# A fused transformer sandwich: the first chunk's shared expert moves behind expert 2 in the list of units

## The chip, the core and the metric

The kernel runs on one core of a Trainium2 chip, as one launch. The metric is the device time of a run in microseconds; 830.98 us is the median of three runs. The engines that matter are TensorE (PE, matrix products and transposes), VectorE (DVE), ScalarE (ACT), GpSimd (POOL) and SyncE (SP, which here only issues transfers). Each engine works through its own list of instructions in order, and semaphores tie the lists together.

## The reference, cut to what matters

The input x is 2 sequences of 1024 tokens with 128 channels. Four sublayers follow one another, each of the form x = x + layernorm(sublayer(layernorm(x))): a causal attention with 16 heads, a mixture of experts, a full attention with 16 heads, and a block that picks 64 tokens of each sequence and runs a small transformer on them. The change lies in the mixture of experts:

```
scores = sigmoid(xf @ gate_w.T); sel = top_k(scores + expert_bias, 2)
h  = square(relu((xf * score_of_expert) @ w_up.T))     # 8 experts, hidden 176, bf16
routed = h @ w_down.T
hs = square(relu(xf @ shared_w_up.T))                  # the shared expert, float32
out = sum over the two chosen experts of routed + hs @ shared_w_down.T
```

The kernel computes all 8 experts for all tokens; the score of an expert that a token didn't choose is zero.

## The kernel before, in words

The 2048 tokens are 4 chunks of 512. A chunk's token-columns XNT (128 channels by 512 tokens) are the moving operand of the stage. Expert number u is expert u % 8 of chunk u // 8, so there are 32 expert units, e0 to e31. One passes through the engines like this:

- TensorE spreads the score over the partitions (`spread_score`, L1669); VectorE multiplies XNT by it (`scale_in`, L1272) into one of three buffers xsT.
- TensorE makes the up product in two halves of 88 hidden rows (`do_unit`, L1703); ScalarE applies relu to each half (`read_unit`, L917).
- VectorE squares (`square`, L1280, both halves in one instruction); TensorE makes the down product (`expert_down`, L1736).
- ScalarE (or, for each fourth expert, VectorE at L1289) rounds the result to bf16 (`round_out`, L945), and TensorE adds it to the chunk's sum in bank 7 (`add_up`, L1755).

The shared expert of a chunk (s0 to s3) is a unit of its own. Its up product is in float32 (L1700), its relu is at L912 and writes `hs`, and GpSimd squares it into `hs2` (`shared_square`, L696). Its down product (L1746) is made by TensorE in the middle of the chunk, in `add_up` of the chunk's fifth expert.

The list `UNITS` sets the order. Beside experts and shared experts it holds other small jobs that share three PSUM banks with them: the scores' columns turned (p), normalised tokens turned (x, t), the gate (g), results turned back (b), and the second attention's projections (q, k, v). Each unit has one or two halves. The halves are numbered through the list (`halves_before`), half h goes to bank 1 + h % 3 (`half_bank`), and TensorE waits before half h until ScalarE has read half h - 3 (`unit_read` at least h - 2).

TensorE, ScalarE and VectorE each loop over the positions i of this list. At an expert's position, and only there, the side jobs of its neighbours are done too (`behind`): TensorE does the spread of expert u + 2 before the unit, then the down product of u - 2 and the sum of u - 3; VectorE does the square of u - 1, the scale-in of u + 2 and, for its share, the rounding of u - 2; ScalarE does the rounding of u - 2 after the unit's read. At the position of a shared expert nothing but the unit itself happens. Some further work is tied to positions by number: ScalarE norms the first sublayer's output for chunk 2 after position 1 and for chunk 3 after position 2 (`norm("post0", 0, ...)`, L776, results in TMP), and the second norm of these chunks, results in XN, after positions 6 and 7. VectorE takes the moments of X for chunk 2 at position 4 and for chunk 3 at position 5 (L999, L1002).

GpSimd has a list of its own order: for chunks 2 and 3 the inverse deviations (`inv_std`: L561, L563, the power at L566, the shift at L570), then the two residual adds X + TMP (L576), then the inverse deviations of the second norm, and only then the square of s0.

```
    for i in range(len(UNITS) + SUM):
        ...
        if i < len(UNITS):
            read_unit(i)
        if i in (1, 2):
            norm("post0", 0, i + 1, ps_tile, TMP)
        if i in (6, 7):
            norm("post0", 1, i - 4, x_tile, XN)
```

Of the kernel before, what the change touches and what calls it, by code (L numbers as in the profile page):

```python
# [226 lines left out]


UNITS = []
for _word in ("e0 e1 s0 e2 e3 p1 e4 e5 e6 x2 e7 x3 e8 g2 e9 g3 s1 e10 e11 b0 e12 p2 e13 e14 e15 e16 e17 p3 s2 "  # L230
              "e18 e19 t0 b1 e20 e21 e22 e23 e24 e25 s3 e26 t1 e27 q0 e28 k1 b2 e29 v0 e30 e31").split():
    UNITS.append(({"e": "expert", "s": "shared", "x": "xnT", "g": "gate", "p": "parts", "b": "back", "t": "turn",
                   "q": "q", "k": "k", "v": "v"}[_word[0]], int(_word[1:])))
# [2017 lines left out]
```

## Time and profile before

| what | us |
|---|---|
| median of three runs (lowest, highest) | 830.98 (830.77, 831.71) |
| the profiled execution | 829.08 |
| its span | 827.3 |
| TensorE matmuls busy | 704.2 (85%) |
| VectorE busy | 683.0 (83%) |
| ScalarE busy | 577.8 (70%) |
| GpSimd busy | 141.3 (17%) |

The mixture of experts takes about 306 to 396 us of the span. The busy shares are averages over four stages with different limits; what one place is worth is read from the waits at that place. Where matmuls of one line follow each other, a row gives their common stretch, with the overlap of their ends taken off.

### The profile page before, as it was taken

How to read it: one execution, taken by the hardware profiler on the slowest of the kernel's cores; microseconds unless marked ns; L12 is line 12 of the kernel's file. 1: busy time of each engine (PE TensorE's matmuls, PEld its weight loads, DVE VectorE, ACT ScalarE, POOL GpSimd, SP SyncE). 2: the span in 40 equal slices, each digit the busy share in tenths (PEclk: the TensorE clock that was granted, in tenths of full speed). 3: DMA queues.
4: the chain of work that ended last, by engine and by line, in shares of the span. 5: the costliest groups of instructions: out<-in, count | busy, mean ns of one | idle time of the engine just before them, and what ended most of it. 6: DMA issues, size and time to landing. Idle time of an engine off the chain costs nothing.

```text
span 827.3 us, 17395 instructions
## 1 busy us (share of the span) xinstructions
PE 704.2 (85%) x6966; PEld 277.4 (34%) x6973; DVE 683.0 (83%) x1183; ACT 577.8 (70%) x1129; POOL 141.3 (17%) x279
## 2 busy tenths in 40 slices
PE   4858899989998887898669999999999999986376
PEld 4523334433333443444221222222222222324365
DVE  5598797788778656997699999999999999785764
ACT  1342777777777658788338999998998988885260
POOL 6223000000000215343340000000000000023130
PEclk9975999999999999999578999999999999999587
DMA  9690012101100000004540011010102000000001
GB/s 284 207 268 29 4 42 42 43 4 41 41 4 3 3 1 1 0 2 171 97 154 3 20 23 40 4 40 4 41 2 41 3 2 4 3 1 2 1 1 51
DMA packets 25548, 35.66 MB, mean 43 GB/s; under 512 B 5705, under 2 KB 12580, under 8 KB 25124
## 3 DMA queue, kind: packets, MB, share of 16 engines
q1 hardware_dynamic: 25468, 34.55, 15.4%
q8 instruction: 55, 0.90, 0.5%
q14 instruction: 25, 0.20, 0.1%
HBM read 20.52 MB, written 14.02 MB: 42 GB/s over the span
## 4 chain that ended last, share of the span: by engine, by line
PE 44%; DVE 36%; ACT 9%; issue 5%; POOL 3%; DMA 1%; SPq 0%; POOLq 0%; DVEq 0%; ACTq 0%
PE ps L1491 15%; DVE nmax L1112 13%; PE ps L1460 10%; DVE nmax_far L1112 10%; PE ps L1431 6%; ACT probs L837 4%; PE ps L1400 2%; DVE nmax_far L1115 2%; ACT OS L826 1%; DVE bn L999 1%; DMA X<-x_in 1%; POOL rstd L566 1%; PE ps L1473 1%; PE ps L1515 1%; PE ps L2170 1%
## 5 line engine op out<-in xcount | busy, mean ns | idle before, releaser
L837 ACT ACTIVATE probs<-ps 128x512 f32<-128x512 f32 (+1 forms) x832 | 438.1, 580 | 118.1 <-PE ps L1460 64.9
L1112 DVE TENSOR_REDUCE nmax<-ps 128x2 f32<-128x1024 f32 (+1 forms) x224 | 266.4, 1201 | 12.8 <-PE ps L1431 7.7
L1491 PE MATMUL ps<-probs,Vx 128*9 128x256 f32 x3328 | 250.5, 377 | 9.7 <-ACT OS L826 7.6
L1112 DVE TENSOR_REDUCE nmax_far<-ps 128x2 f32<-128x1024 f32 (+1 forms) x160 | 190.9, 1193 | 8.1 <-PE ps L1431 6.9
L1431 PE MATMUL ps<-TK,TQ 48*128 48x512 bf16 (+3 forms) x896 | 164.1, 378 | 33.2 <-DVE nmax L1112 15.6
L1460 PE MATMUL ps<-TQ,TK 51*128 51x512 bf16 (+3 forms) x896 | 161.7, 369 | 5.7 <-ACT probs L837 1.8
L1460 PEld LDWEIGHTS ps<-TQ,TK 51*128 51x128 bf16 x896 | 41.3, 93 | 167.2 <-ACT probs L837 151.4
L1491 PEld LDWEIGHTS ps<-probs,Vx 128*9 128x9 f32 x3328 | 51.8, 88 | 125.2 <-issue 66.4
L615 POOL TENSOR_TENSOR nmax<-nmax,zeros 128x16 bf16<-128x16 f32 x32 | 7.0, 220 | 466.4 <-DVE nmax L1120 405.3
L1431 PEld LDWEIGHTS ps<-TK,TQ 48*128 48x128 bf16 x896 | 43.0, 95 | 76.3 <-DVE nmax L1112 35.6
L1440 PE MATMUL ps<-half_bf 64*128 64x128 bf16 (+2 forms) x384 | 28.6, 227 | 0.0
L917 ACT ACTIVATE arena<-ps 88x512 bf16<-88x512 f32 x44 | 23.9, 609 | 6.4 <-PE ps L1703 6.4
L1473 PE MATMUL ps<-half_bf 64*128 64x128 bf16 (+2 forms) x384 | 27.6, 222 | 0.0
L1115 DVE TENSOR_REDUCE nmax<-ps 128x4 f32<-128x512 f32 (+1 forms) x16 | 14.7, 955 | 14.4 <-PE ps L1440 14.4
L566 POOL TENSOR_TENSOR rstd<-veps,neg_half 128x4 f32<-128x4 f32 x24 | 25.5, 1062 | 1.4
L1400 PE MATMUL ps<-XNT,wqk 128*128 128x512 f32 x40 | 22.9, 717 | 2.2 <-DVE wqk L1190 1.7
L1515 PE MATMUL ps<-ident,OS 128*128 128x128 f32 x128 | 21.4, 291 | 1.8 <-ACT OS L826 1.6
L826 ACT ACTIVATE OS<-ps 128x512 f32<-128x512 f32 x32 | 19.3, 603 | 4.9 <-PE ps L1491 4.9
L1440 PEld LDWEIGHTS ps<-half_bf 64*128 64x128 bf16 x384 | 19.7, 101 | 8.8 <-issue 2.2
L1473 PEld LDWEIGHTS ps<-half_bf 64*128 64x128 bf16 x384 | 19.8, 99 | 6.9 <-issue 1.0
L813 ACT ACTIVATE arena<-full 128x1024 bf16<-128x1024 f32 x8 | 8.5, 1057 | 19.0 <-DVE full L1098 18.9
L999 DVE BATCH_NORM_STATS2 bn<-X 128x6 f32<-128x128 f32 x64 | 13.8, 279 | 7.1 <-DMA X<-x_in 6.9
(240 smaller groups left out, 791.5 us busy)
## 6 DMA issues: line engine op xcount, KB each, us to landing
stack<-arena SPq DMA_DIRECT2D x8, 768.0 KB, 4.1
TQ<-stack SPq DMA_DIRECT2D x32, 192.0 KB, 3.6
TK<-stack SPq DMA_DIRECT2D x32, 192.0 KB, 4.7
stack<-arena SPq DMA_DIRECT2D x8, 512.0 KB, 4.6
stack<-arena SPq DMA_DIRECT2D x8, 256.0 KB, 2.3
arena<-down_in SPq DMA_DIRECT2D x1, 1536.0 KB, 7.2
X<-x_in SPq DMA_DIRECT2D x2, 512.0 KB, 6.5
TMP<-rope_in SPq DMA_DIRECT2D x1, 1024.0 KB, 10.5
```

Of the source, the lines that this page charges most:

```text
L566: pool.tensor_tensor(rstd[:, t], veps[:, t], neg_half[:, t], ALU.pow).then_inc(done, 1)
L826: act.activation(OS[:, qh, :], bank(VALUE_BANK), ACT.Copy).then_inc(ev, 1)
L837: act.activation(probs[:, s % 2, j, 0:width], ps[:, second_bank(L, n, s, j), 0:width], ACT.Exp, scale=SCALE).then_inc(exps, 1)
L1112: dve.tensor_reduce(dst[:, :, pairs[0]], ps[:, at:at + 2, 0:keys], AX.X, ALU.max, negate=True)\
L1115: dve.tensor_reduce(dst, ps[:, at:at + 2, 0:2 * keys].rearrange("p e (r k) -> p e r k", r=2), AX.X, ALU.max, negate=True).then_inc(taken, 1)
L1400: ins = pe.matmul(ps[:, at + 2 * r + c, :], wqk[L][:, side, r, :], XNT[:, T * b + CW * c:T * b + CW * c + CW], start=True, stop=True)
L1431: ins = pe.matmul(ps[:, at + e, keys * r:keys * r + keys], TQ[rows, buf, pair, P * qt:P * qt + P], TK[rows, buf, pair, 512 * half:512 * ha ...
L1440: ins = pe.matmul(o[:, :, keys - P + 64 * x:keys], half_bf[rows, x, 0:P], m.to_broadcast([64, len(pairs), P - 64 * x]), start=False, stop= ...
L1460: ins = pe.matmul(ps[:, second_bank(L, n, s, 2 * pair + e), off:off + 512 - c0], TK[rows, buf, pair, P * kt:P * kt + P], TQ[rows, buf, pai ...
L1473: ins = pe.matmul(o, half_bf[rows, x, 0:P], m, start=False, stop=(x == 1), skip_group_check=True)
L1491: ins = pe.matmul(ps[32 * j:32 * j + VW, VALUE_BANK, q0:q1], Vx[:, n, kt, j, :], probs[:, s % 2, j, off:off + q1 - q0], start=(first and p ...
L1515: ins = pe.transpose(ps[:, plan.bank_of(what), P * q:P * q + P], OS[:, qh, P * q:P * q + P], ident[:, :])
```

## The change

The order of two neighbours in the list of units is exchanged: s0 and e2. Everything that depends on position follows from the list.

```
-for _word in ("e0 e1 s0 e2 e3 p1 e4 e5 e6 x2 e7 x3 e8 g2 e9 g3 s1 e10 e11 b0 e12 p2 e13 e14 e15 e16 e17 p3 s2 "
+for _word in ("e0 e1 e2 s0 e3 p1 e4 e5 e6 x2 e7 x3 e8 g2 e9 g3 s1 e10 e11 b0 e12 p2 e13 e14 e15 e16 e17 p3 s2 "
```

Expert 2 becomes position 2 with halves 4 and 5, and s0 becomes position 3 with halves 6 and 7. The side jobs tied to expert 2 (spread 4 and down 0 on TensorE, square 1 and scale-in 4 on VectorE, round 0 on ScalarE) move with it. The norm that follows position 2 on ScalarE stands behind the read of expert 2 where it stood behind that of s0. GpSimd's list is the same, but its square of s0 waits for 8 halves read instead of 6. From position 4 on nothing differs.

## Rows read from the trace of the kernel before

**Rows 1.** ScalarE in order of time: start, length, line, tiles, count, idle before
```profile
311.44 1.50 ACT L776 ACTIVATE TMP<-ps,shift,rstd 128x128 f32<-128x128 f32 x4
312.82 1.07 ACT L912 ACTIVATE probs<-ps 88x512 f32<-88x512 f32 x2
313.82 1.50 ACT L776 ACTIVATE TMP<-ps,shift,rstd 128x128 f32<-128x128 f32 x4
315.21 1.07 ACT L917 ACTIVATE probs<-ps 88x512 bf16<-88x512 f32 x2
316.16 0.60 ACT L945 ACTIVATE arena<-ps 128x512 bf16<-128x512 f32 x1
316.64 1.09 ACT L917 ACTIVATE arena<-ps 88x512 bf16<-88x512 f32 x2
...
318.55 1.12 ACT L917 ACTIVATE arena<-ps 88x512 bf16<-88x512 f32 x2
320.87 1.65 ACT L776 ACTIVATE XN<-X,shift,rstd 128x128 f32<-128x128 f32 x4 [1.21 <-POOL shift L570]
...
325.39 1.06 ACT L917 ACTIVATE arena<-ps 88x512 bf16<-88x512 f32 x2
...
329.76 0.60 ACT L924 ACTIVATE XNT<-ps 128x512 f32<-128x512 f32 x1 [0.91 <-PE ps L1387]
```

**Rows 2.** The chain of waits: start, length on the chain, what
```profile
320.64 0.21 POOL shift L570
...
408.17 2.08 PE ps L1400 x2
...
415.52 1.05 PE ps L1400 x2
```

**Rows 3.** GpSimd in order of time
```profile
313.74 1.26 POOL L576 TENSOR_TENSOR X<-X,TMP 128x512 f32<-128x512 f32 x1
315.40 1.26 POOL L576 TENSOR_TENSOR X<-X,TMP 128x512 f32<-128x512 f32 x1 [0.40 <-ACT TMP L776]
318.96 0.23 POOL L561 TENSOR_SCALAR veps<-mv 128x4 f32<-128x4 f32 x1 [2.29 <-DVE mv L1002]
...
319.46 1.04 POOL L566 TENSOR_TENSOR rstd<-veps,neg_half 128x4 f32<-128x4 f32 x1
...
323.06 1.89 POOL L696 TENSOR_TENSOR probs<-probs 88x1024 f32<-88x1024 f32 x1
```

**Rows 4.** VectorE in order of time
```profile
310.09 0.66 DVE L1272 TENSOR_TENSOR probs<-XNT,ps 128x512 bf16<-128x512 f32 x1
...
316.31 0.90 DVE L1280 TENSOR_TENSOR probs<-probs 88x1024 bf16<-88x1024 bf16 x1 [3.02 <-ACT probs L917]
317.14 0.67 DVE L1272 TENSOR_TENSOR probs<-XNT,ps 128x512 bf16<-128x512 f32 x1
...
318.52 0.35 DVE L1002 BATCH_NORM_AGGREGATE mv<-bn 128x2 f32<-128x6 f32 x4
...
319.83 0.65 DVE L1280 TENSOR_TENSOR arena<-arena 88x1024 bf16<-88x1024 bf16 x1
...
323.99 1.50 DVE L1280 TENSOR_TENSOR probs<-probs 88x1024 bf16<-88x1024 bf16 x1 [1.12 <-ACT probs L917]
```

**Rows 5.** TensorE in order of time
```profile
310.41 1.95 PE L1700 MATMUL ps<-XNT,supT 128*88 128x512 f32 x4
...
313.47 0.41 PE L1703 MATMUL ps<-probs,moe_b 128*88 128x512 bf16 x1 [0.68 <-ACT probs L912]
...
315.85 0.41 PE L1703 MATMUL ps<-arena,moe_b 128*88 128x512 bf16 x1 [1.10 <-ACT probs L917]
...
326.12 0.80 PE L1703 MATMUL ps<-arena,moe_b 128*88 128x512 bf16 x2 [0.73 <-DVE probs L1272]
```

**Rows 6.** By stretch: length, each engine's busy time (instructions), TensorE's granted clock, DMA
```profile
330.00:340.00 10.00, 9.61 (x51) 5.59 (x51) 8.89 (x19) 8.13 (x18) 2.17 (x2) 1.00 0.00 1
...
412.00:414.00 2.00, 2.00 (x4) 0.37 (x4) 0.91 (x1) 0.14 (x1) 0.00 (x0) 0.59 0.00 0
```

## The prediction

> **What bounds the kernel now.** I read the chain of waits first, then each engine's list in order of time through the start of the mixture-of-experts stage. Read the lists side by side: in one row see what the engine waited for, and in the other engines' rows see when that was ready.
>
> The move touches the units at about 310 to 316 us. ScalarE's list [rows 1] has no gap between its start at 311.44 and the end of expert 4's read. That read is two relus, 1.12 us from 318.55, so it ends at 319.67. Then comes the only wait of the opening: 1.21 us, released by GpSimd's shift at L570. The chain runs through that shift [rows 2]. Followed upward: the shift (320.64, 0.20 us) ends the GpSimd sequence that begins at 318.96 [rows 3]. It begins when VectorE's moments of X, chunk 2, end at 318.87 [rows 4]. Those stand on VectorE behind square 2 (316.31) and scale-in 5 (317.14), and square 2 waits for ScalarE's read of expert 2 [rows 4]. That read stands at 315.21 [rows 1], behind the first chunk's shared expert (L912, 312.82) and a second norm (313.82). So a long loop ScalarE, VectorE, GpSimd, ScalarE starts with the read of expert 2. The read of s0 has no such successor: its square on GpSimd comes after the whole norm sequence, at 323.06 [rows 3].
>
> Behind the wait ScalarE runs without a gap to about 328.85, then idles 0.91 us for TensorE [rows 1]. TensorE has taken the chain over: it started expert 7 at 326.12 after a wait [rows 5] and then has work to do, with 9.61 of 10 us busy in 330 to 340 at a granted clock of 1.00 [rows 6]. The row of that wait names VectorE's L1272, the last to end; in the code the product needs the bank of expert 6's first half, which ScalarE has read by 325.39 + 0.59 = 325.98 [rows 1]. TensorE's other gaps before 320 us (0.68 us ahead of expert 2, 1.10 us at 315.85) end on ScalarE and cost nothing by themselves.
>
> **The change part by part.** Nothing is added or removed, and no DMA is issued by the moved units. Only the two entries at positions 2 and 3 swap.
>
> TensorE: s0 is four passes, 1.95 us with their overlap, so about 0.43 us each [rows 5]. Expert 2 is two products of 0.38 us. The new order is spread 4, expert 2, down 0, s0, spread 5, expert 3. The wait ahead of spread 4 (scale-in 2, begun at 310.09) ends at 310.75. Expert 2 is then through at about 311.6, against 313.88 (its second half begins at 313.47 and lasts 0.41). The first half of s0 follows down 0 at about 312. Its second half needs the bank of expert 2's first half, read by ScalarE until 312.82 + 0.59 = 313.41, so it runs from 313.46 and spread 5 begins at 313.46 + 2 x 0.43 = 314.33.
>
> ScalarE: its order becomes norm, expert 2, norm, round 0, s0, expert 3, in place of norm, s0, norm, expert 2, round 0, expert 3. The set of instructions is the same and the durations are 1.07 for either read [rows 1]. So expert 2 is read in s0's old slot, 312.82 to 313.89, which is 2.39 us earlier. The second norm stays at 313.82. Round 0 goes to 315.21, s0 to 315.69, and expert 3 still stands at 316.64. This holds if TensorE delivers: the second half of expert 3 needs the bank that s0's first half leaves at 315.69 + 0.59 = 316.28. The like hand-over in the old order started TensorE 0.05 us after the read ended (315.85 [rows 5]). So the product runs 316.33 to 316.74, and ScalarE wants it at 316.64 + 0.48 = 317.12. It is 0.38 us early. Cost zero while this cover lasts.
>
> VectorE: square 1 and scale-in 4 move one place up the list and were idle-bounded anyway. Square 2 may start at 313.92, but GpSimd has just begun its residual add of chunk 2 (313.74 to 315.00 [rows 3]). The trace shows what that does: square 5 began at 323.99 inside GpSimd's product (323.06 to 324.95) and ended at 325.49, 0.54 us after it; square 2 of now began at 316.31 inside the add that ends at 316.66, and ended at 317.21, 0.55 us after it [rows 3, 4]. So square 2 ends at 315.00 + 0.55 = 315.55, not 317.21: 1.66 us of the 2.39 are left. Scale-in 5 and the moments follow back to back as they do now, with spread 5 there since 314.71. The moments end at 318.87 - 1.66 = 317.21. GpSimd's other add (315.40) may itself be held until 315.55 and end at about 316.8, still ahead of this. The shift then ends at 320.84 - 1.66 = 319.18.
>
> ScalarE again: its next slot behind expert 4 is half a read after the last start. The second relu of expert 4, 0.60 us long, starts at 319.67 - 0.60 = 319.07, and ScalarE starts its next instruction of this size 0.48 after the last (316.16 to 316.64 [rows 1]), so the slot is at 319.55. The shift is there 0.34 us before it. So the norm begins at 319.55 instead of 320.87. **The gain is 1.32 us.** The remaining 0.34 us of GpSimd's advance is slack, and the wait is gone whole: what is late next is ScalarE's own queue, up to expert 6's read (325.39, to become 324.07) and with it expert 7 on TensorE. For VectorE the same stretch has 1.66 us advance, more than needed. From expert 7 on no order differs and each engine starts from operands 1.32 us earlier, so I carry the gain whole through the experts and the second attention. No row of before shows a shifted tail, so I bound the carrying by 0 (swallowed by a wait) and 1.66 us (the advance of VectorE and GpSimd, should they and not ScalarE prove the limit), and take 1.32, as the row at 325.39 is ScalarE's.
>
> A row and a rule differ here. Square 3 began at 319.83, inside GpSimd's power of four columns (319.46, 1.04 us), and took its plain 0.65 us [rows 3, 4]. The Trainium skill (SBUF — State Buffer, Who interferes with whom) states that a VectorE instruction with two SBUF inputs and a GpSimd one that reads SBUF exclude each other for the whole instruction. The large operations above obey it; this small one does not in the trace. Held to the rule, square 3 would end at 317.80 + 1.04 + 0.55 = 319.39, push the shift to about 319.59 and leave a gain of 1.25. I go by the row.
>
> The sum: the profiled execution took 829.08 us, 827.3 of it the span; 829.08 - 1.32 = 827.76. The median of the runs is 830.98, 1.90 above the profiled one, and I take the gain off the median: **829.66 us**, or 0.16% faster. What a measurement of this kernel can tell from no change is 0.2%, 1.66 us, so this forecast is "the same" by that bound: faster begins at 829.32.
>
> **The rivals.**
> (a) Swallowed later. VectorE's and GpSimd's waits on each other in 337 to 357 us could take back what is won. For it: squares stretch whenever they fall into a GpSimd operation (0.90 and 1.50 against 0.65 us [rows 4]). Against: behind expert 7 all engines shift together and no transfer with a date of its own stands in the stage. Time: 830.98.
> (b) Slower: the bank of s0. The place is expert 3's second half, which waits for s0's first read. It decides if that hand-over, with its product, comes more than 0.38 us late; each us beyond goes onto ScalarE's queue, and past 0.38 + 1.32 = 1.70 us the kernel is slower. For it: the like wait was TensorE's longest before 320 (1.10 us [rows 5]), and s0 now stands in between with passes that take 1.95. Against: s0's second half is due at ScalarE at 316.17 and finished by 314.5. With a hand-over 3 us late: 830.98 + 1.30 = 832.3.
> (c) The clock adds. TensorE's granted clock is 0.59 in 412 to 414 [rows 6], where it climbs from 1.2 to 2.4 GHz after a stretch at 0.50. Two products of L1400 take 2.08 us before and 1.05 after [rows 2]. If the rise moves by 1.3 us against the work, half of that is won or lost, 0.65 us. Won: 829.0. Lost: 830.3, inside the range of the forecast and (a). Nothing shows which.
>
> **How the numbers follow.** Forecast 0.55 (829.66, own range 829.2 to 830.3), (a) 0.15, (b) 0.06, (c) with the gain 0.24 at 829.0. Faster by over 0.2%: nearly all of (c) and a fifth of the forecast, 0.33. Slower by over 0.2%: (b) and a sliver of (a), 0.07. Within: 0.60. The range takes in (a) and (c) with the runs' spread (830.77 to 831.71) and leaves out (b): 828.3 to 831.3.
>
> **What would show it.** Expert 2's relus at about 312.8 and s0's at 315.7; square 2 ending near 315.5 and stretched to some 1.6 us; the moments of X, chunk 2, ending near 317.2; GpSimd's shift near 319.2; ScalarE without a gap from 311.4 to about 327.5, with its norm at 319.5; expert 7 on TensorE near 324.8; all sums at 390 about 1.3 earlier. I am wrong if expert 3's relus start after 317, if the shift still ends the norm's wait, or if the lead of 1.3 us at expert 7 has changed by the last store.

## The result, and the profile after

| | kernel before | changed kernel |
|---|---|---|
| median, us (runs; lowest to highest) | 827.85 (20; 825.20 to 831.71) | 825.22 (20; 821.54 to 831.77) |
| profiled execution / its span, us | 829.08 / 827.3 | 825.43 / 823.6 |

The ratio is 0.9959 (95% interval 0.9941 to 0.9976): 3.4 us faster by the ratio (the medians differ by 2.6, the means by 3.0), where 1.32 was forecast, and 825.22 lies outside the stated range of 828.3 to 831.3. Two facts stand out at once. With 20 runs the kernel before has a median of 827.85, not the 830.98 of its first three runs. And the kernel before alone spreads over 6.5 us, the changed one over 10.2. Two single runs in the set of e1, of 2019.63 us (changed) and 1202.88 us (before), stand far apart from all others and are left out below.

The predicted step itself is in the trace as drawn. The two profiled executions differ by 0.30 us ahead of the change (ScalarE's read of expert 0 starts at 308.98, before at 309.28); add 0.30 to compare with the rows of before. ScalarE in order of time (start, length, line, tiles, idle before) in the changed kernel:

```profile
311.15 1.51 ACT L776 ACTIVATE TMP<-ps,shift,rstd 128x128 f32<-128x128 f32 x4
312.53 1.08 ACT L917 ACTIVATE probs<-ps 88x512 bf16<-88x512 f32 x2
313.53 1.50 ACT L776 ACTIVATE TMP<-ps,shift,rstd 128x128 f32<-128x128 f32 x4
314.92 0.61 ACT L945 ACTIVATE arena<-ps 128x512 bf16<-128x512 f32 x1
315.40 1.08 ACT L912 ACTIVATE probs<-ps 88x512 f32<-88x512 f32 x2
316.35 1.09 ACT L917 ACTIVATE arena<-ps 88x512 bf16<-88x512 f32 x2
...
318.26 1.12 ACT L917 ACTIVATE arena<-ps 88x512 bf16<-88x512 f32 x2
319.22 1.68 ACT L776 ACTIVATE XN<-X,shift,rstd 128x128 f32<-128x128 f32 x4
...
323.73 1.11 ACT L917 ACTIVATE arena<-ps 88x512 bf16<-88x512 f32 x2
```

Against [rows 1]: expert 2's read is in s0's old slot, expert 3's read has not moved, and the norm into XN has lost its 1.21 us of idle time. It starts at 319.22 + 0.30 = 319.52 in place of 320.87.

VectorE and GpSimd in the changed kernel, where the loop that released the norm ran before [rows 2 to 4]:

```profile
313.64 1.62 DVE L1280 TENSOR_TENSOR probs<-probs 88x1024 bf16<-88x1024 bf16 x1 [0.79 <-ACT probs L917]
315.19 0.67 DVE L1272 TENSOR_TENSOR probs<-XNT,ps 128x512 bf16<-128x512 f32 x1
...
316.56 0.35 DVE L1002 BATCH_NORM_AGGREGATE mv<-bn 128x2 f32<-128x6 f32 x4
...
317.88 0.65 DVE L1280 TENSOR_TENSOR arena<-arena 88x1024 bf16<-88x1024 bf16 x1
```

```profile
313.45 1.26 POOL L576 TENSOR_TENSOR X<-X,TMP 128x512 f32<-128x512 f32 x1
...
317.51 1.04 POOL L566 TENSOR_TENSOR rstd<-veps,neg_half 128x4 f32<-128x4 f32 x1
318.69 0.20 POOL L570 TENSOR_TENSOR shift<-neg_mean,rstd 128x4 f32<-128x4 f32 x1
```

Square 2 is stretched to 1.62 us by GpSimd's add (ends at 314.71) and ends 0.55 after it. The moments end at 316.91, forecast 317.21 - 0.30. The shift ends at 318.89, forecast 319.18 - 0.30.

TensorE in the changed kernel:

```profile
311.60 1.02 PE L1700 MATMUL ps<-XNT,supT 128*88 128x512 f32 x2
313.18 1.09 PE L1700 MATMUL ps<-XNT,supT 128*88 128x512 f32 x2 [0.55 <-ACT probs L917]
...
316.05 0.41 PE L1703 MATMUL ps<-arena,moe_b 128*88 128x512 bf16 x1 [1.34 <-ACT probs L912]
...
324.50 0.81 PE L1703 MATMUL ps<-arena,moe_b 128*88 128x512 bf16 x2 [0.72 <-ACT arena L917]
```

Expert 3's second half runs at 316.05, for which 316.33 - 0.30 was forecast, and expert 7 starts at 324.50, where 326.12 - 0.30 - 1.32 = 324.50. The wait of that product is now laid at ScalarE's door, as the code says, and not at VectorE's as in [rows 5].

So 1.32 us are where they were predicted. The spans differ by 3.7, and the rest arises where the kernels are the same. The lead of an execution over the profiled one of before, read as the difference in start of the same VectorE instruction, shows where (minus is earlier; the columns are the time in the trace of before):

```
execution                  309    331    396    450    750    827
changed (the result)     -0.30  -1.62  -1.58  -3.07  -3.07  -3.65
changed, e1              +0.08  -1.25  -0.96  -2.82  -2.85  -3.31
changed, e5              +1.22  -0.12  +1.31  +1.37  +1.35  -0.31
changed, e12             -0.64  -1.98  -2.32  +1.35  +1.37  -0.01
changed, e14             -0.30  -1.64  -0.18  -0.33  -0.30  -2.14
before, e2               +3.23  +3.82  +3.87  +2.53  +2.49  +3.92
before, e13              -0.65  -0.06  -0.04  -1.36  -1.35  -3.96
before, gap filled, e4   +1.30  +1.32  +1.31  +1.36  +1.32  -0.34
```

From 309 to 331 every changed execution gains 1.32 to 1.34. From 331 on all of these lists are the same, and they part by as much as +1.97 (e12) and -3.90 (e13, the kernel before).

The columns skip one place where the two profiles mislead. At 349 us VectorE comes to a small product (L1247) while an add of 128x512 on GpSimd (L576) is open. In the first profile of before the product took 0.19 us, in the changed kernel 1.29:

```profile
348.94 0.19 DVE L1247 TENSOR_TENSOR esc<-esc,chosen 128x32 f32<-128x32 f32 x1
```

```profile
347.35 1.29 DVE L1247 TENSOR_TENSOR esc<-esc,chosen 128x32 f32<-128x32 f32 x1
```

So 0.65 us of the lead seem lost from 350 to 385, in the very place that rival (a) names. But e13, the kernel before unaltered, is late by as much there against that first profile, and so is e4 (1.28 us for the same instruction). It was a lucky moment of the first profile and not a loss of the change, and by 396 nothing is left of it.

The view by stretch (last four columns: GpSimd's busy time, TensorE's granted clock, DMA share, GB/s) tells by what the executions part. The kernel before, the changed kernel, and the kernel before in e13, each in the opening of the second attention:

```profile
393.00:413.00 20.00, 11.96 (x35) 4.24 (x35) 14.30 (x34) 6.47 (x15) 6.47 (x14) 0.50 0.56 100
413.00:440.00 27.00, 20.48 (x99) 6.10 (x99) 24.46 (x23) 11.78 (x18) 9.31 (x8) 0.69 0.32 118
```

```profile
393.00:413.00 20.00, 12.21 (x42) 4.22 (x41) 14.93 (x34) 8.05 (x17) 6.25 (x13) 0.66 0.50 92
413.00:440.00 27.00, 20.24 (x123) 6.22 (x125) 25.52 (x24) 12.63 (x22) 9.34 (x8) 0.75 0.32 118
```

```profile
393.00:413.00 20.00, 11.70 (x40) 3.98 (x38) 14.40 (x34) 6.92 (x17) 6.69 (x14) 0.66 0.54 110
413.00:440.00 27.00, 20.23 (x109) 6.16 (x109) 25.03 (x24) 12.50 (x20) 9.32 (x8) 0.75 0.32 118
```

The pattern of the clock doesn't belong to the kernel. e13, the kernel before unaltered, has the granted clocks of the changed one (0.66 and 0.75) and a span of 823.3, below the changed kernel's 823.6; in e12 the changed kernel has 0.54 and 0.63 in the same two stretches. The 1.5 us that the changed kernel wins between 396 and 450 against the first profile of before is therefore no property that two profiles can show. The total goes with the clock: of the 20 runs of the changed kernel, those with a mean granted clock of 0.942 took 821.5 to 823.7, those at 0.927 and 0.928 took 829.9 and 831.8.

### The profile page after: what moved, and what is told of

The parts are those of the page before. It is cut to its first block, busy times and chain, and to the rows that moved or that the text cites. A ratio compares the mean times of both kernels' runs of the same rounds, so it can differ in the third digit from the quotient of the medians.

```text
span 823.6 us, 17402 instructions
## 1 busy us (share of the span) xinstructions
PE 702.4 (85%) x6973; PEld 276.8 (34%) x6973; DVE 683.2 (83%) x1183; ACT 578.1 (70%) x1129; POOL 141.4 (17%) x279
## 4 chain that ended last, share of the span: by engine, by line
PE 29%; DVE 17%; ACT 7%; issue 3%; POOL 1%; POOLq 0%; DVEq 0%; ACTq 0%
PE ps L1491 11%; PE ps L1460 7%; DVE nmax_far L1112 7%; DVE nmax L1112 5%; PE ps L1431 4%; ACT probs L837 3%; ACT OS L826 1%; PE ps L2170 1%; DVE bn L999 1%; PE ps L1400 1%; ACT XN L776 1%; ACT TMP L2034 0%; DVE full L1896 0%; DVE Y L1135 0%; PE ps L1407 0%
```

## The experiments

Theory 1 was that the local 1.32 us is all of it. Theory 2 was that the new order also holds the clock up. Theory 3, formed after e8, was that work that arrives earlier meets the clock's changes otherwise in the stages behind. Each kernel was timed in five rounds beside the kernel before. The experiments ran in four sets, e1 to e4, e5 to e8, e9 to e12 and e13 to e16, and the ratios of a set share one group of 32 to 35 runs of the kernel before: if that group stands high or low, all four ratios shift together.

**e1, e2: the two kernels again, unaltered.**

> The changed kernel once more, unaltered, for its clock in another execution. In the two profiles the local gain is 1.32 us (ScalarE's norm and expert 7 on TensorE), as worked out; the spans differ by 3.65, and 0.30 of that stands ahead of the change. Theory 1: the rest is the chance of where the stretches at 1.2 GHz fall, and the change is worth 1.3 us; then this trace has the 1.3 at expert 7 again and another sum of half-clock time. Theory 2: the order itself keeps the clock up more often; then the mean clock here lies above that of the unaltered kernel before, run beside it, by over 0.003, and the time about 3.4 us below it.

> The kernel before, unaltered, to have its clocks and a second trace beside those of e1. Theory 1: mean clock as in e1 up to chance, time 1.3 us above e1. Theory 2: mean clock lower by over 0.003; more stretches at 1.2 GHz, above all one that starts in the experts (312 to 390 us), where the order before leaves TensorE with 0.6 us of work in the 4 us from 319.3 to 323.3.

Measured: e1 0.9974 (0.9954 to 0.9993), e2 0.9997 (0.9974 to 1.0020). The mean clocks are 0.9327 and 0.9325: theory 2's 0.003 isn't there. But e2's trace has what theory 2 asked for, a fall of the clock in the experts, as do e3's and e13's.

**e3: the local gain taken back with ScalarE.**

```
+                if i == 6:
+                    for k in range(3):
+                        act.activation(spare[:, k, :], XNT[:, 0:CW], ACT.Copy).then_inc(sem("spare"), 1)
                 if i in (6, 7):
                     norm("post0", 1, i - 4, x_tile, XN)
```

> The changed kernel with three added copies of 128x512 on ScalarE (results unused) ahead of the norm of X, chunk 2, at position 6: about 1.44 us, which takes the local gain away and leaves the order. Theory 1 and theory 2 both expect the norm to start near its old place, 1.4 us later than in e1. Theory 1: time back at that of the kernel before, within 0.2 us of it plus chance. Theory 2: also back, since TensorE's gap is back; a rival, that the order itself gains elsewhere, expects 2 us less than before.

Measured: 1.0012 (0.9988 to 1.0037), level with before. Put the wait back and the gain is gone. The hold is 0.24 us longer than the gain. TensorE in e3 (this kernel's line numbers; its ScalarE list has the three copies at 319.43 and the norm at 320.99, 1.56 us behind the empty slot):

```profile
319.42 0.60 PE L1740 MATMUL ps<-arena,moe_b 88*128 88x512 bf16 x2
323.21 0.39 PE L1759 MATMUL ps<-probs,ident_bf 128*128 128x512 bf16 x1 [3.20 <-ACT probs L946]
...
324.79 1.06 PE L1391 MATMUL ps<-ident,XN 128*128 128x128 f32 x4
```

Behind a gap of 3.20 us four transposes take 1.06 us; without the fall they take 0.60, as in the next block.

**e4: TensorE's gap filled, in the order of before.**

```
+                if i == unit("expert", 5):
+                    pe.wait_ge(sem("xsT"), 7)
+                    for k in range(8):
+                        pe.matmul(bank(SPREAD_BANK[0]), pick_bf[:, 0:1].to_broadcast([P, P]), esc3T[:, 0:CW],
+                                  start=True, stop=True)
                 if behind(i, ADD) is not None:
                     add_up(behind(i, ADD))
```

> The kernel before with eight added products of 128x512 on TensorE (results overwritten by the next spread) in its gap at 321.1 to 323.0, ahead of the sum of expert 2; they end before ScalarE's rounding does. No dependent work moves. Theory 1: the time of the kernel before, within chance. Theory 2: TensorE's gap costs clock; with the gap filled the mean clock rises by 0.003 or more and the time falls by about 2 us.

Measured: 0.9986 (0.9965 to 1.0007), mean clock 0.9339 against 0.9326. TensorE in e4:

```profile
322.45 1.90 PE L1773 MATMUL ps<-YT,pick_bf 128*128 128x512 bf16 x8
...
325.90 0.60 PE L1387 MATMUL ps<-ident,XN 128*128 128x128 f32 x4
```

Nothing dependent moved (the table: +1.30 to +1.32), and the clock held. The interval, -2.9 to +0.6 us, holds zero, the 0.4 us worked out below and the 2 us of theory 2 alike, so the total decides nothing; the mean clock rose by 0.0013 where theory 2 asked for 0.003. How often does the clock fall there? The same stretch in e13, the kernel before, and in the changed kernel:

```profile
320.00:330.00 10.00, 8.09 (x30) 4.17 (x30) 6.39 (x10) 8.31 (x19) 4.00 (x6) 0.83 0.00 0
```

```profile
320.00:330.00 10.00, 7.83 (x39) 4.54 (x40) 6.17 (x10) 9.11 (x21) 3.04 (x3) 1.00 0.00 0
```

Of the six profiled executions that have TensorE's long gap (before, e2, e3, e9, e10, e13), four show a clock below 1.00 there (e2, e3, e10, e13). In e4, where it is filled, and in the eleven where it is shortened (e6, and the changed order in all its forms but e3; 1.64 us in the changed kernel), none does. Where it falls, the lead shifts by +0.56 to +0.68 (e13: -0.65 at 309 to -0.06 at 331). Four of six at about 0.6 is 0.4 us for an average run up to 331, an estimate from six executions. This part of theory 2 was sized at 2 us and is 0.4. Whether the change keeps it to the end isn't shown: two of the ten executions with the new order (e5 and e14) lose 1.4 us between 331 and 396, where their clock is low from 384.3 to 391.2 and from 382.6 to 389.4; none of the seven with the order of before (before, e2, e4, e6, e9, e10, e13) loses more than 0.1 there.

**e5: the changed kernel a third time.**

> The changed kernel a third time, to separate the time that hangs on the clock from the rest. Both theories have the 1.32 us at expert 7 again. Theory 1 (a local gain and nothing else): at equal time at 1.2 GHz the runs stand 1.3 us below the kernel before (e1 gave 1.9, plus or minus 0.4), and the mean clock is that of the kernel before. Theory 2 (the order also keeps the clock up): mean clock higher by over 0.002, mean time 3 us lower.

Measured, in 9 runs: 0.9931 (0.9903 to 0.9959), mean clock 0.9383 against 0.9316. Here theory 2 seems right. Yet its trace, which is of one execution, runs level with e4's from 396 to the end (the table): the lead it had at 331 is gone by 396, and its granted clock over 320 to 390 is 0.96 where e4's is 1.00. So one execution can keep the 1.32 us to expert 28 and lose it ahead of the second attention.

**e6, e7: the wait avoided in another way.** ScalarE's second norms stand one position later, in the order of before (e6) and of the change (e7).

```
-                if i in (6, 7):
-                    norm("post0", 1, i - 4, x_tile, XN)
+                if i in (7, 8):
+                    norm("post0", 1, i - 5, x_tile, XN)
```

> The order of before; ScalarE's second norms of chunks 2 and 3 stand one position later (7 and 8 in place of 6 and 7), so that rounding 2 and the read of expert 5 no longer wait behind the norm that waits for GpSimd. If that wait was the price, rounding 2 starts 2.9 us earlier (322.43 to about 319.55) though square 2, the moments and the shift stay where they are (320.84). Expert 7 is then held by ScalarE's read of expert 6 no longer, and the shared down product by GpSimd's square (ends 324.95) or square 5: 325.4 in place of 327.2, a gain of 1.8 us. The rival, that the early read of expert 2 brings the gain in another way, expects nothing here.

> The changed order and the norms one position later. Rounding 2 is where it is after the norm's wait is gone in any case, and expert 6 is read before the norm of chunk 3: expert 7 about 1.6 us earlier than in e5, the shared down product 1.6 us earlier (GpSimd's square of s0 ends at about 323.3, square 5 at 323.9). Together 2.9 us below the kernel before in the trace up to 335 us, if the two gains add; 1.8 if they are one and the same.

Measured: e6 0.9953 (0.9925 to 0.9981), e7 0.9948 (0.9922 to 0.9974). Leads: e6 from -0.90 to -2.55, a gain of 1.65 (1.8 expected); e7 from +0.51 to -2.12, 2.63 (2.9 expected). The two gains add but for 0.34 us. In e6 the order is untouched, so it was ScalarE's wait that cost. The next bound is the one named, GpSimd's square of s0. TensorE in e6:

```profile
324.54 1.98 PE L1746 MATMUL ps<-probs,sdnT 88*128 88x512 f32 x4 [0.59 <-POOL probs L696]
```

e7 has the largest local gain, but its runs (mean 826.1) can't be told from e5's (825.3) beside it.

**e8: the shared expert behind expert 3.** The list begins with "e0 e1 e2 e3 s0 p1".

> The shared expert one place later still, behind expert 3. ScalarE's list from 311.4 on is full in the changed kernel, and only its order changes again: the same 1.3 us as the change, not twice that. If instead each place that s0 goes back brought an earlier read and a gain, it would be 2.4 us or more.

Measured: 0.9958 (0.9931 to 0.9985). The lead goes from +1.21 to +0.27: 0.94, less than the change. ScalarE in e8:

```profile
318.36 0.59 ACT L912 ACTIVATE probs<-ps 88x512 f32<-88x512 f32 x1
319.22 0.59 ACT L912 ACTIVATE probs<-ps 88x512 f32<-88x512 f32 x1 [0.27 <-PE ps L1700]
```

TensorE in e8, just before:

```profile
317.08 0.39 PE L1755 MATMUL ps<-arena,ident_bf 128*128 128x512 bf16 x1 [1.56 <-ACT arena L945]
317.31 1.88 PE L1700 MATMUL ps<-XNT,supT 128*88 128x512 f32 x4
```

Now TensorE's sum of expert 0 (L1755) stands ahead of s0 in its list and waits 1.56 us for ScalarE's rounding. So the two halves of s0, four float32 passes, come only when ScalarE already wants them, and ScalarE idles. The price is 0.38 us. It is of the kind of rival (b), ScalarE kept waiting around s0, though not by the hand-over of a bank that (b) named. One place back hides s0; two places back uncover it.

**e9 to e12: delays ahead of everything, in the first attention** (e9 and e10 on the kernel before, e11 on the changed one). The diff with e11's counts; e9 has 6 and 9, e10 has 3 and 5.

```
+        if L == 0 and n == 3 and s == 0:                       # VectorE
+            for k in range(4):
+                dve.tensor_tensor(spare[:, k, :], XNT[:, 0:256], XNT[:, 256:512], ALU.add) ...
+        if L == 0 and n == 3 and s == 0 and part == 0:         # TensorE
+            for k in range(6):
+                pe.matmul(bank(VALUE_BANK) ..., ident_bf[:, :], ident_bf ..., start=True, stop=True)
```

> The kernel before with a delay of about 2.0 us in the first attention, long ahead of the change: six added sums of 128x256 on VectorE and nine products of 128x512 on TensorE (results unused) at group 3. Nothing else moves. Theory 1: whatever follows is 2.0 us late, so the time is 2.0 above that of the kernel before. Theory 3 (the traces e1 to e8: with the order changed, the opening of the second attention, 393 to 450 us, mostly costs 1.5 us less, because the stretches at 1.2 GHz lie otherwise against the work, and work later by some us meets them otherwise too): part of the 2.0 comes back there; the time is 0 to 1 us above before.

> The same with half the delay, three sums and five products, about 1.0 us. Theory 1: 1.0 us above the kernel before. Theory 3: not in proportion; e3, whose experts ran 0.8 us late, won 0.7 back by 450 us, so about 0.3 above.

> The changed kernel with four sums and six products at the same place, about 1.3 us, so that everything behind expert 7 stands where the kernel before has it, with the new order. Theory 1: 1.3 us above the changed kernel and level with before. Theory 3: level with before too, and 2.5 to 3 us above the changed kernel run beside it, since the extra is lost along with the 1.3.

> The changed kernel beside these three. Theory 1: 1.3 us below before. Theory 3: 2.5 us below before, of which 1.3 stand at expert 7 in the trace and most of the rest arises between 393 and 450 us.

Measured: e9 1.0014 (0.9990 to 1.0038), e10 0.9994 (0.9971 to 1.0017), e11 0.9981 (0.9958 to 1.0003), e12 0.9988 (0.9966 to 1.0010). The traces have the delays at the place: 2.0, 1.2 and 1.4 us. Both theories' figures lie inside the intervals of e9 (-0.8 to +3.2 us) and e10 (-2.4 to +1.4 us), so neither decides. e11 stands no higher than e12 in spite of its 1.4 us: the difference is -0.6 us, plus or minus 2.6, and theory 3's 2.5 to 3 above e12 is not borne out. Nor is the rest of its forecast for e12: between 396 and 450 that trace doesn't win but loses 3.67 us.

**e13 to e16: a control, and the same arrival with the new order.** e13 is the kernel before, e14 the changed kernel, e15 is e11 again. e16 adds this at the start of the second attention:

```
                         dve.wait_ge(sem("back_ps3"), 1)
+                        for k in range(4):
+                            dve.tensor_tensor(spare[:, k, :], XNT[:, 0:256], XNT[:, 256:512], ALU.add) ...
```

> The kernel before, unaltered, as a control beside the next three. In e5 to e12 nearly every altered kernel, later ones too, stands 1 to 2 us lower than its shift says, against the runs of the kernel before beside them. Level with those runs (ratio 1.000, plus or minus 0.002): the comparison is sound. Lower by over 0.0015: part of the extra is in the comparison and not in the kernels.

> The changed kernel. Against e13: theory 1 (local gain only) 1.3 us lower; theory 2 or 3 (the clock adds) 2.5 to 3 us lower.

> The changed kernel with the 1.4 us of delay in the first attention, as in e11, which came 1.9 us below the kernel before and level with the changed one, where both theories had it level with before. If the extra belongs to the order of the units (theory 2): 1 to 1.5 us below e13. If it belongs to the shift (theory 3), or there is none (theory 1): level with e13.

> The changed kernel with four added sums of 128x256 on VectorE (1.3 us) ahead of the moments of chunk 3 at the start of the second attention: the experts keep their gain and the attention starts where the kernel before starts it. Theory 1: level with e13. Theory 2: 1 to 1.5 us below e13. Theory 3: level with e13, and 2.5 to 3 above e14.

Measured: e13 1.0015 (0.9990 to 1.0040), e14 0.9988 (0.9968 to 1.0007), e15 0.9974 (0.9950 to 0.9997), e16 1.0007 (0.9989 to 1.0026). The control is level within its interval. e16 (four sums, 1.43 us in its trace) is level with the runs of before beside it (-0.9 to +2.2 us), as theories 1 and 3 have it and not theory 2; against e13, which the expectation names, it is 0.7 us lower, plus or minus 2.6, which excludes none of them. e15 repeats e11, and there theory 2's figure is met (2.2 us below before, 3.4 below e13) and the level that the others expected is not. By the totals, then, a delay of 1.4 us ahead of the experts costs nothing that these runs can measure, and one behind them costs the gain.

The traces show where the first went. The lead in four places of the first attention and at the start of the experts, read as above:

```
execution                    100    200    290    309
before, delay 2.0, e9      +0.27  +2.31  +0.84  +2.02
before, delay 1.2, e10     +1.88  +3.05  +1.61  +2.74
changed, delay 1.4, e11    +1.41  +2.81  +1.35  +1.17
changed, delay 1.4, e15    -1.38   0.00  -1.48  -1.52
```

The delay is there at 200, and 1.44 to 1.48 us are won back by 290. TensorE's granted clock over 280 to 290 is 1.00 in these four and 0.83 in both first profiles. e14, without a delay, and e15 in one wider stretch:

```profile
280.00:310.00 30.00, 25.68 (x247) 11.90 (x244) 18.00 (x73) 18.07 (x38) 7.31 (x18) 0.89 0.01 1
```

```profile
280.00:310.00 30.00, 25.30 (x252) 12.30 (x253) 19.46 (x76) 19.28 (x41) 8.31 (x20) 0.94 0.01 1
```

Of the 14 executions without this delay four (e1, e2, e12, e13) win the same 1.47 us there; of the four with it, all do. Five of these eight (e2, e9, e10, e12, e13) lose 0.85 to 1.2 us again by 309; e11 and e15 don't. So e11 and e15 did not do what they were made for: their experts did not start later (the lead at 309 is no worse than at 100), and the kernels were never put back to the place of before. That work which arrives later can meet the clock otherwise, theory 3's thought, is seen here, ahead of the experts. In e16 the delay of 1.43 us stays whole: its lead goes from -0.75 at 331 to +0.61 at 396 and +0.68 at 750.

## Why the prediction was wrong

**Held.** The loop through GpSimd as the price of the old order, each of its times (to 0.03 us), the stretched square 2 with its 0.55, the 0.34 of slack, ScalarE's own list as the next limit, and the 1.32 us: 1.32 to 1.34 in five executions of the changed kernel. Square 3 (317.88) again took 0.65 inside GpSimd's power, so the gain of 1.25 did not come. By that measurement the rule of the Trainium skill (SBUF — State Buffer, Who interferes with whom) does not hold for a square that begins inside this power of 128x4. The other way round the trace agrees with it: a power that began inside a square took 1.52 us in place of 1.04.

**The step that failed first: the base.** "I take the gain off the median: 829.66" leant on 830.98, three runs within 0.94 us of each other. Over 20 runs the median is 827.85. This alone is 3.13 of the 4.44 us between 829.66 and 825.22 (the other 1.31 is what the medians differ by, 2.63, less the 1.32), and the spread of those three set a range 3.0 us wide, where the kernel before alone runs from 825.20 to 831.71. Nor is 827.85 the last word: in the four sets of the experiments, on three chips, the kernel before had medians of 829.96, 830.36, 828.75 and 827.98. A base known to some 2 us can't carry a range of 3.

**The second: "(c) The clock adds", priced at 0.65 us, and the carrying, bounded by 0 and 1.66.** In the traces equal instruction lists behind 331 us part by -3.9 to +2.0 us, not 0.65. The prediction's own sign of being wrong came with it: the lead of the profiled pair was 1.32 us at expert 7 (its start of 0.30 taken off) and 3.35 at the last store. And one effect on the clock that the swap does have was not seen. The kernel before, in the stretch of the norm's wait:

```profile
319.30:323.30 4.00, 0.97 (x4) 0.35 (x6) 3.58 (x11) 2.79 (x7) 3.55 (x8) 1.00 0.00 0
```

TensorE is busy for 0.97 of 4 us (the 0.6 in the expectation of e2 was too low). In this execution the clock held; in four of six it fell behind such a stretch, for about 0.6 us each time. The reading "cost nothing by themselves", on TensorE's gaps that end on ScalarE, stopped at 320 and overlooked the one behind it.

**Size.** Five comparisons of the changed kernel give 0.9959, 0.9974, 0.9931, 0.9988 and 0.9988. Weighted by their intervals that is 0.9971, 2.4 us, but they scatter nearly twice as far as the intervals allow, so the uncertainty is some 1.5 us, and the 1.32 lies inside it.

For the experiments the mean clock of every run is on record, so their totals can be compared at equal clock. Over the 136 runs of the kernel before in the four sets a straight line gives 0.54 us for each 0.001 of mean clock, and with it the scatter within a set falls from 2.4 to 1.0 us. With that slope, the mean time of each kernel less that of the kernel before beside it, in us, next to what the traces lead one to expect, the clock's share left out:

| | as measured | at equal clock | from the traces |
|---|---|---|---|
| changed: e1, e5, e12, e14 | -1.8, -5.0, -2.1, -1.5 | -1.8, -1.4, -0.8, -1.6; mean -1.4 ± 0.4 | -1.3 |
| e3, gain taken back | +0.9 | -0.2 ± 0.8 | +0.2 |
| e4, gap filled | -0.5 | +0.2 ± 0.7 | 0 |
| e6, norms later | -4.0 | -2.4 ± 0.6 | -1.65 |
| e7, both | -4.2 | -2.8 ± 0.7 | -2.6 |
| e8, two places back | -3.0 | -1.1 ± 0.7 | -0.9 |
| e9, e10, delay on before | +1.3, -0.8 | +1.6, +0.5 (± 0.7) | +2.0, +1.2 |
| e11, e15, delay on changed | -1.9, -2.3 | -0.2, -0.2 (± 0.6) | +0.1 |
| e16, delay behind the experts | +0.6 | -0.7 ± 0.5 | +0.1 |
| before again: e2, e13 | +0.7, +0.9 | +0.6, -0.6 (± 0.8, 0.6) | 0 |

At equal clock the change is worth 1.4 us: that is the local gain, and nothing of size beside it. e6, e10 and e16 lie 0.7 to 0.8 below the last column, at or beyond their intervals, and why is open. The rest of the raw average of 2.6 goes with a mean clock 0.0022 higher than that of the runs beside it. Whether the new order raises the clock or chance did is not settled. For it: the clock in the experts, 0.4 us. For chance: e1 and e14 have no higher clock at all, and the kernel before in e13 has one 0.0029 lower than its own runs beside it. For the 20 runs of the result the clocks of the kernel before are not on record, so its 3.4 us can't be divided this way.

**Rivals.** (a), swallowed later, did not come in the change: at equal clock the whole 1.3 us is in the total. (b) did not come in the change; its kin did, small, in e8. "Slower" was rightly at 0.07. "The same" at 0.60 for 0.2% was too much: the true gain of about 0.2 to 0.4% lay on the bound.

## What to carry to other kernels

Find the wait, then follow it through every engine back to the instruction that started the loop: the unit to move is the one that stands in front of that start and feeds nothing soon. It may go back only until its producer is late: one place here, not two. And before forecasting a total, ask how far the same kernel spreads with its clock. A local gain of 0.16% can be read to 0.02 us in a trace, hardly at all in the raw total, and to some 0.4 us in the totals of 44 runs once their mean clocks are set beside their times. And look in the trace whether an added delay is still there at the place that it is meant to shift.

## What the runs showed of the hardware

A gap of TensorE of 1.9 to 3.2 us (e13, e3), with another of 0.89 just ahead of it in the order of before, was followed in four of six executions by a fall of its clock to the lower level (1.2 GHz), and four transposes went from 0.60 to 1.06 us. In twelve executions with the gap shortened or filled there was no fall. The shortened gap is still 1.64 us against 1.91 up to the same product; what the new order removes beside is the 0.89. (Where that product has no record the two gaps read 1.86 and 2.14.) These are counts of executions, and what sets a fall is not shown.

A delay ahead of a place need not reach it: 1.4 us in the first attention were won back by 290 us, with the granted clock over 280 to 290 at 1.00 in place of 0.83 (e11, e15), while 1.4 us at the start of the second attention stood to 750 us (e16). Over 136 runs of the kernel before, 0.001 of mean granted clock went with 0.54 us of 829.

Two VectorE squares ran inside GpSimd's 128x4 power unhindered (0.65 us in both kernels), while a power that began inside a square took 1.52 us in place of 1.04 in the changed kernel:

```profile
319.48 1.52 POOL L566 TENSOR_TENSOR rstd<-veps,neg_half 128x4 f32<-128x4 f32 x1
```
